# A graph-network kernel: one tile of every second super is fetched row by row over SyncE's queue

**Profile.** One profiled execution on the slowest core, in us unless ns is written; L12 is line 12 of the kernel. 1 busy time (PEld: TensorE's weight loads), 2 busy tenths in 40 slices (PEclk: granted clock), 3 DMA queues, 4 the chain that ended last, 5 costly groups with the idle time before them and its releaser, 6 DMA issues.

```text
span 6779.8 us, 119564 instructions
## 1 busy us (share of the span) xinstructions
PE 5671.4 (84%) x38344; PEld 4673.5 (69%) x38345; DVE 4295.0 (63%) x7146; ACT 3174.7 (47%) x5259; POOL 3802.1 (56%) x4021
## 2 busy tenths in 40 slices
PE   2888888888888888888768888888888888888887
PEld 1777777767777777777647777676777777777775
DVE  3766666666666666666646666666666666666665
ACT  1555445445454554544334444444544444544442
POOL 6355555555555555555455555555555555555553
PEclk7999999989988998988878898888888888888888
DMA  4111111111111111111111111111111111111110
GB/s 106 46 34 47 34 47 37 44 34 47 47 34 47 34 48 34 47 34 47 34 38 29 40 32 36 40 28 37 32 40 29 39 28 40 29 39 29 40 28 20
DMA packets 197580, 263.42 MB, mean 39 GB/s; under 512 B 95731, under 2 KB 165864, under 8 KB 184127
## 3 DMA queue, kind: packets, MB, share of 16 engines
q1 hardware_dynamic: 61809, 216.76, 9.5%
q0 software_dynamic: 128192, 33.07, 5.6%
q10 hardware_dynamic: 7026, 6.21, 0.4%
HBM read 195.83 MB, written 55.02 MB: 37 GB/s over the span
## 4 chain that ended last, share of the span: by engine, by line
PE 67%; issue 15%; another core or an unknown queue 9%; ACT 5%; DVE 2%; DVEq 0%; DMA 0%; ACTq 0%; POOL 0%; POOLq 0%; SPq 0%
PE ps_all L723 47%; PE ps_all L733 8%; PE ps_all L756 3%; PE ps_all L710 3%; PE ps_all L746 3%; ACT src_hot L604 3%; PE ps_all L777 3%; ACT src_hot L608 2%; DVE shared L1135 1%; ACT h_sb L571 0%; DVE fan L1090 0%; PE ps_all L763 0%; ACT shared L577 0%; PE ps_all L905 0%
## 5 line engine op out<-in xcount | busy, mean ns | idle before, releaser
L723 PE MATMUL ps_all<-parts,src_hot 125*128 125x400 f32 x18048 | 3875.4, 371 | 286.0 <-issue 208.6
L723 PEld LDWEIGHTS ps_all<-parts,src_hot 125*128 125x128 f32 x18048 | 3543.8, 205 | 515.7 <-issue 409.3
L536 POOL DMA_INDIRECT xg<-in_x,idx x2027 | 1919.0, 947 | 1434.0 <-issue 549.9
L536 POOL DMA_INDIRECT xg<-h_rows,idx x1979 | 1868.4, 944 | 1428.6 <-issue 526.0
L1135 DVE TENSOR_TENSOR shared<-ps_all,at_hot 128x400 f32<-128x400 f32 x2256 | 1208.4, 567 | 1920.9 <-remote 1247.9
L604 ACT ACTIVATE src_hot<-keys,neg_key 128x384 fp32r<-128x384 int16 (+1 forms) x3072 | 1617.0, 600 | 1703.4 <-remote 1127.6
L1090 DVE TENSOR_TENSOR fan<-xg,ps_all 128x1280 f32<-128x1280 f32 x784 | 1159.0, 1478 | 89.7 <-DVE xg L1143 37.1
L608 ACT ACTIVATE src_hot<-src_hot 128x1536 fp32r<-128x1536 f32 (+1 forms) x768 | 1122.2, 1461 | 72.3 <-ACT src_hot L604 3.0
L733 PE MATMUL ps_all<-fan,h_sb 128*32 128x160 f32 x12544 | 785.4, 317 | 413.7 <-issue 363.2
L1143 DVE TENSOR_REDUCE xg<-shared 128x48 f32<-128x1200 f32 (+1 forms) x768 | 1057.0, 1376 | 75.5 <-DVE shared L1135 1.4
L733 PEld LDWEIGHTS ps_all<-fan,h_sb 128*32 128x32 f32 x12544 | 383.0, 112 | 757.3 <-issue 708.5
(11 more groups left out here) (120 smaller groups left out, 1469.5 us busy)
## 6 DMA issues: line engine op xcount, KB each, us to landing
keys<-key_d SPq DMA_DIRECT2D x96, 768.0 KB
h_d<-h_sb SPq DMA_DIRECT2D x49, 1056.0 KB
h_sb<-h_d SPq DMA_DIRECT2D x49, 1056.0 KB
xg<-in_x,idx POOLq DMA_INDIRECT x2027
xg<-h_rows,idx POOLq DMA_INDIRECT x1979
ef<-in_ef_t SPq DMA_DIRECT2D x49, 420.0 KB
acc_all<-agg_t SPq DMA_DIRECT2D x1, 3161.0 KB
idx<-in_src_tiles SPq DMA_DIRECT2D x98, 32.0 KB
```

The source lines that it names most:

```text
L536: pool.indirect_dma_start(out=xg[:, buf, at, 0:C], out_offset=None, in_=rows_of, in_offset=bass.IndirectOffsetOnAxis(ap=idx[:, buf, at:at ...
L723: last = pe.matmul(ps_g[j], src_hot[0:KP, k % 2, kb, j * P:(j + 1) * P], parts[0:KP, m, kb, :], start=(kb == 0 and m == 0), stop=(kb == KB ...
```

**Old kernel.**

| | before |
|---|---|
| median of 3 runs | 6787.69 us |
| the profiled execution's own time | 6781.82 us |
| its span in the profile | 6779.8 us |
| mean granted clock of TensorE | 0.876 of full speed |
| TensorE, VectorE, ScalarE, GpSimd busy | 84%, 63%, 47%, 56% |
| GpSimd's indirect gathers | 2027 in round 0, 1979 in round 1 |
| q1, the queue of SyncE's transfers | 61809 packets, 216.76 MB |

**Computes.**

```python
w = relu(edgefeats @ fnet_w1 + fnet_b1) @ fnet_w2 + fnet_b2      # a 16x16 matrix of each edge
W = w.reshape(-1, nc, nc)
for _ in range(2):
    xj = hx[edge_src]                                            # the row of each edge's source node
    m = einsum('ei,eio->eo', xj, W)
    agg = segment_sum(m, edge_dst) * inv_deg[:, None]
    hx = gru_cell(agg, hx, ...)
out = layernorm(x + hx)
```

**Patch.** The first tile of step 7 (`SP_TILE`, tile 56 when counted from 0) is left out of GpSimd's gathers in the supers of odd number. In its place SyncE loads the 128 source numbers into registers, 32 at a time, and starts one DMA of one row (64 bytes) for each. Rows 0 to 63 are sent for in `emit` of the same super, rows 64 to 127 in `emit` of the next. The load of `keys` moves behind these rows in `emit`. VectorE's spread of step 7 waits for four more semaphores. `GT`, `BY_PE` and so TensorE's share of the tiles stay as they are.

```diff
--- before.py
+++ after.py
@@ -32,6 +32,8 @@
 LN_EPS = 1e-5
 BY_PE = ((2, 3, 3, 3, 3, 3, 3, 3), (3, 3, 3, 3, 3, 3, 3, 3))
 LEAD = 4
+SP_TILE = HT * (HPS - 1)
+REGS = 32
 OWN_OF = ((0, (0,)), (0, (1,)), (0, (2, 3)), (1, (0, 1)), (1, (2, 3)))
 LOOP_PAIRS = 7
 GT = [max(r[k] for r in BY_PE) for k in range(HPS)]
@@ -51,7 +53,7 @@
     return [(first + j, sum(GT[:k + 1]) - some + j, HT * (k + 1) - some + j) for j in range(some)]
 
 
-def gnn_program(nc, x, x_t, src_tiles, src_pe_rows, src_pe_cols, dst_rows, dst_tiles, ef_t, w1_diag, w2_io, w2_oi,
+def gnn_program(nc, x, x_t, src_tiles, src_sp, src_pe_rows, src_pe_cols, dst_rows, dst_tiles, ef_t, w1_diag, w2_io, w2_oi,
                 gates, gate_b, mix_w, out):
     N, C = x.shape
     NSUP = dst_rows.shape[0]
@@ -91,17 +93,17 @@
         whole = rnd * NSUP + par
         return whole % 2, i + (whole // 2 + 1)
 
-    def pool_places(rnd, s, k):
+    def pool_places(rnd, s, par, k):
         made = 0 if isinstance(s, int) and s == 0 else BY_PE[rnd][k]
-        return [at for at in range(k * HT, (k + 1) * HT - made) if is_real(s, at)]
+        return [at for at in range(k * HT, (k + 1) * HT - made) if is_real(s, at) and not (par == 1 and at == SP_TILE)]
 
     def landed(rnd, i, par, k):
         buf, _ = ring(rnd, i, par)
-        earlier = sum(len(pool_places(r, s, k)) for r in range(rnd) for s in range(NSUP)
+        earlier = sum(len(pool_places(r, s, s % 2, k)) for r in range(rnd) for s in range(NSUP)
                       if ring(r, s // 2, s % 2)[0] == buf)
-        usual = HT - BY_PE[rnd][k]
-        first = len(pool_places(rnd, 0, k)) - usual if par == 0 else 0
-        last = len(pool_places(rnd, NSUP - 1, k)) - usual if isinstance(i, int) and i == PAIRS else 0
+        usual = HT - BY_PE[rnd][k] - (par == 1 and k == SP_TILE // HT)
+        first = len(pool_places(rnd, 0, 0, k)) - usual if par == 0 else 0
+        last = len(pool_places(rnd, NSUP - 1, 0, k)) - usual if isinstance(i, int) and i == PAIRS else 0
         return i * (16 * usual) + 16 * (earlier + usual + first + last)
 
     def keys_use(rnd, i, par):
@@ -278,6 +280,7 @@
         s_ef = [sem(f"s_ef{k}") for k in range(2)]
         s_idx = [sem(f"s_idx{k}") for k in range(2)]
         s_xg = [[sem(f"s_xg{m}_{k}") for k in range(HPS)] for m in range(2)]
+        s_row = [[sem(f"s_row{r}_{n}") for n in range(P // REGS)] for r in range(ROUNDS)]
         s_src = sem("s_src")
         s_src_col = sem("s_src_col")
         s_staged = sem("s_staged")
@@ -422,6 +425,28 @@
                 sp.dma_start(bias[:], gate_b).then_inc(s_gru, 16)
                 sp.dma_start(mix[:], mix_w).then_inc(s_gru, 16)
 
+            def keys_of_next(rnd, i, par):
+
+                sup, (buf, _) = 2 * i + par, ring(rnd, i, par)
+                wait_pos(sp, s_src_hot, pe_total(rnd) if is_first(i, par) else pe_count(rnd, sup, 0))
+                sp.dma_start(keys[:, 1 - buf, :],
+                             key_d[bass.ds(sup + 1, 1), :].to_broadcast([P, TG * P])).then_inc(s_keys[1 - buf], 16)
+
+            def fetch_rows(rnd, s, buf, chunks):
+
+
+                rows_of = x if rnd == 0 else table2
+                for n in chunks:
+                    _, nodes = nc.values_load_multi_w_load_instructions(
+                        src_sp[bass.ds(s, 1), n * REGS:(n + 1) * REGS], engines=(mybir.EngineType.SP,),
+                        min_val=0, max_val=N - 1, skip_runtime_bounds_check_because="src numbers rows of x")
+                    if n == 0:
+                        wait_pos(sp, s_own, len(OWN_OF) * (rnd * NSUP + s - 1))
+                    for e, node in enumerate(nodes):
+                        lo = n * REGS + e
+                        sp.dma_start(xg[lo:lo + 1, buf, SP_TILE, 0:C],
+                                     rows_of[bass.ds(node, 1), :]).then_inc(s_row[rnd][n], 16)
+
             for rnd in range(ROUNDS):
                 def emit(i, par, rnd=rnd):
                     sup = 2 * i + par
@@ -447,12 +472,8 @@
                         sp.wait_ge(s_key, 1)
                         sp.dma_start(key_d.rearrange("s (h w) -> (s h) w", h=2), key_out).then_inc(s_key_d, 16)
                         sp.wait_ge(s_key_d, 16)
-                    if not is_last(i):
-                        wait_pos(sp, s_src_hot, pe_total(rnd) if is_first(i, par) else pe_count(rnd, sup, 0))
-                        sp.dma_start(keys[:, 1 - buf, :],
-                                     key_d[bass.ds(sup + 1, 1), :].to_broadcast([P, TG * P])).then_inc(
-                                         s_keys[1 - buf], 16)
                     if rnd == 0 and isinstance(i, int) and i == 0 and par == 1:
+                        keys_of_next(rnd, i, par)
                         loads_of_later()
                     if rnd == 0 and not is_first(i, par):
                         sp.wait_ge(s_relu, sup * HPS)
@@ -474,6 +495,12 @@
                             sp.wait_ge(s_parts, rnd + 1)
                         sp.dma_start(h_sb[:, buf].rearrange("p t k -> p (t k)"),
                                      h_d[bass.ds(sup, 1)].rearrange("a p w -> p (a w)")).then_inc(s_h_in[buf], 16)
+                    if par == 1:
+                        fetch_rows(rnd, sup, buf, (0, 1))
+                    elif not is_first(i, par):
+                        fetch_rows(rnd, sup - 1, 1 - buf, (2, 3))
+                    if not (is_last(i) or rnd == 0 and isinstance(i, int) and i == 0 and par == 1):
+                        keys_of_next(rnd, i, par)
                     if is_first(i, par) and rnd > 0:
                         sp.wait_ge(s_g, pe_total(rnd))
                         sp.wait_ge(s_table, 16 * NS * rnd)
@@ -532,7 +559,7 @@
                         if not (rnd == 0 and isinstance(i, int) and i == 0):
                             wait_pos(pool, s_p, (rnd * NSUP + sup) * HPS + (k - LEAD + 1))
                             pool.nop(nofuse=True)
-                        for at in pool_places(rnd, sup, k):
+                        for at in pool_places(rnd, sup, par, k):
                             pool.indirect_dma_start(
                                 out=xg[:, buf, at, 0:C], out_offset=None, in_=rows_of,
                                 in_offset=bass.IndirectOffsetOnAxis(
@@ -1087,6 +1114,9 @@
                 dve.wait_ge(s_xg[buf][k], landed(rnd, i, par, k))
                 if not is_first(i, par):
                     dve.wait_ge(s_xg_pe, pe_count(rnd, 2 * i + par, sum(BY_PE[rnd][:k + 1])))
+                if par == 1 and k == SP_TILE // HT:
+                    for n in range(P // REGS):
+                        dve.wait_ge(s_row[rnd][n], 16 * REGS * (i + 1))
                 dve.tensor_tensor(fan[:, k % 2],
                                   xg[:, buf, k * HT:(k + 1) * HT, 0:C].unsqueeze(3).to_broadcast([P, HT, C, WIN]),
                                   hot[:, k % 2].unsqueeze(2).to_broadcast([P, HT, C, WIN]),
@@ -1412,6 +1442,7 @@
         "x": lay(x),
         "x_t": lay(x_groups.reshape(GROUPS, gn, C).transpose(0, 2, 1).reshape(P, gn)),
         "src_tiles": lay(src_p.transpose(0, 2, 1).reshape(NSUP * P, TPS)),
+        "src_sp": lay(src_p[:, SP_TILE]),
         "src_pe_rows": lay(src_pe.reshape(2 * NSUP, TG * P // 2)),
         "src_pe_cols": lay(src_pe.transpose(2, 0, 1).reshape(P, NSUP * TG)),
         "dst_rows": lay(dst_p.reshape(NSUP, SE)),
```

**Predicted.** It took TensorE, busy 84% of the span, to bound the kernel. The gather saved almost nothing and SyncE's added loads and rows just fit, so the sum was zero to a few us a pair: 6,800 us, range 6,740 to 7,060.

**Effect.** New time over old: 1.1045, so slower.

| | before | after |
|---|---|---|
| median | 6789.0 us (10 runs) | 7498.14 us (10 runs, 7489.87 to 7521.57) |
| ratio | | 1.1045, 95% interval 1.1021 to 1.1068 |
| the profiled execution's own time, its span | 6781.82, 6779.8 us | 7465.4, 7463.3 us |
| mean granted clock of TensorE | 0.876 | 0.861 |

The kernel became 709 us slower, 14.8 us in each of the 48 pairs of supers.

What follows compares the result with a forecast made beforehand.

Steps and rivals of the forecast that it cites:

- TensorE sets the pace: In the supers, TensorE is busy 84% of the span and its matmuls fill most of the chain that ended last.
- A gather less: On GpSimd, in every second super: saves 0.94 us busy and 0.30 us gap, 60 us over 48, almost nothing of the end.
- A register load of 0.3 us: On SyncE's queue: a load takes 0.305 us from SBUF, estimated about the same from DRAM; 32 x 0.3 a batch.
- Without their waits I estimate 0.5: On SyncE's queue: issues stand 0.60 to 0.63 us apart, estimated at 0.5 without their waits; 32 x 0.5 a batch.
- The wait for the own sums: On SyncE's queue, before the first half of the rows: TensorE's own sums end 27.6 us into the super.
- The second half: Rows 64 to 127 on SyncE's queue: take 51 us, wanted by VectorE's spread at 63 us, so it just fits.
- The rival it named: SyncE's rows cost more, keys land at 88 us, some 12 late per pair: 7,370 or 7,080 us; slower by over 1% 0.39.

**Why the prediction was wrong.**

It forecast no change (6,800 us, at most 7,060) and the kernel takes 7,498 us, 10.4% more. The main cause: SyncE's queue became a serial loop over each pair of supers that is longer than the work of the pair. The 128 row DMAs stand 0.78 us apart on average, as GpSimd's gathers slow their issue from 0.40 us, and half of them stand behind a wait of 22 us for the buffer to come free. With half as many row DMAs, each filling two rows, and order, waits and register loads kept, the kernel is only 1.25% above the one before.

- **"TensorE sets the pace", and TensorE's and VectorE's work stays.** The work stayed. The pace went to SyncE's queue, which holds 39% of the chain that ended last after the change and 0% before. TensorE's waits for the hots that ScalarE makes out of the keys rose from 68.2 to 619.5 us, and those for VectorE's spread from 43.8 to 523.7 us.
- **A gather less takes "almost nothing of the end".** Wrong. It was read from the waits: GpSimd waits for TensorE, and almost nobody waits for a gather. With 47 gathers left out and nothing in their place the kernel is 0.72% faster, 48 us. With four of five gathers left out it is 24.8% faster. In the traces the cost shows as issue gaps on TensorE and as a lower granted clock (0.876 with all gathers, 0.979 with one in five), and not as a wait for a gather.
- **A register load of 0.3 us.** Too dear. 32 registers come in one load of 3.32 us behind a pointer load of 1.09 us, 4.4 us where 9.6 were counted.
- **"Without their waits I estimate 0.5" for an issue.** The step that failed. Where no gather runs it is 0.40 us, where GpSimd's gathers follow one another 0.88 us, on average 0.78 us. The estimate was taken from three issues that follow one another, and carried to 64 in a row, through stretches in which GpSimd gathers. With four of five gathers left out the average falls to 0.42 us. In one odd super of round 1 the first half takes 58.5 us, one register load among it, where 16 + 9.6 + 16 = 42 us were summed, and the keys go out 80.8 us into the super and not at 69. Over round 1 the median is 78 us, over round 0 82 us.
- **The wait for the own sums (TensorE's last products that read the old rows in the buffer) at 27.6 us.** Right in kind: it stands in the loop. With the wait taken out, the rows sent to a place that nothing reads and the tile gathered by GpSimd again, the kernel takes 7,015.8 us, and 7.1 of the 10.4 points are gone. The wait ended at 22 to 24 us in the median, 4 to 6 us earlier than summed.
- **The second half "takes 51 us and is wanted at 63, so it just fits".** It took some 56 us. But the moment at which it is wanted is not fixed either: after the late keys, the last spread of that super was ready 47.7 us in, as the engines make good a part of the delay. So a pair pays at both places, 18 us of wait for the keys on ScalarE (883.5 us over 48 pairs), part of which TensorE absorbs, and some 11 us at the spread.
- **The rival it named,** a dearer row with late keys, 7,370 us if nothing is absorbed, was the right mechanism in part. It sent for the keys at 83 us, near the 80.8 us measured, but two errors cancel in that by luck: it put 0.61 us for an issue, which is too little, and 16 us for a load of 32 registers, which is too much. It had the keys as the one place of loss. With the keys moved ahead of the rows again the kernel still takes 7,422.6 us, 9.4% above before, as the same lateness comes out at the spread. The range excluded this outcome although the text had worked it out.

That the row DMAs fill the pair can be seen from the medians of the odd and the even supers of round 0: 24.1 us to the first row, 57.3 us for the 64 rows and a load, 5.6 us to the next emit; there 7.6 us to the first row, 49.3 us for 64 rows and a load, 7.0 us for landing, last spread and end of the super. The sum is 150.9 us, and a pair of that round takes 150.6 us in the median, where it took 134.4 before.

**What to carry to other kernels.**

Price a queue of many small issues by its pace while the other engines are at work, and add up the whole loop (wait, loads, issues, landing, last reader, next start) against the period of the work. Where it is longer, another order within the queue only moves the loss: here it gave back 1.1 of 10.4 points. The Trainium skill, "DMA: Bandwidth & Descriptors", section "Issuing engines are not separate DMA queues", says that starting DMAs on several engines saves only sequencer time. Here it was sequencer time that was spent: one gather of 0.95 us and a 0.30 us gap on GpSimd became 128 issues and four loads, about 116 us of SyncE (the 57.3 and 49.3 us above, and two more loads of 4.4 us). And before an engine is called free because nobody waits for it, take a part of its work away and measure.

**What the runs showed of the hardware.**

- Where indirect gathers follow one another on GpSimd every 1.25 us, instructions of SyncE and TensorE come slower. SyncE's row issue goes from 0.40 us in the median to 0.88 us on average, and of its register operations for the rows (29 to 37 ns in the median over the span) one in ten takes some 0.7 us. TensorE shows gaps of up to some 1.2 us before single matmuls that wait for nothing. Lone gathers, one a step, do little: with them the rows that fall beside a gather stand 0.47 us apart on average, 0.40 in the median. Whether it is the making of descriptors, the transfers or something else of the gathers was not tried.
- Four of five gathers left out took a kernel that TensorE seemed to bound from 6781.2 to 5103.8 us, TensorE's busy share from 84% to 96% and its mean granted clock from 0.876 to 0.979.
- Gaps on TensorE are followed by a lower granted clock. In the kernel before, after 8.45 us in which TensorE was busy for 3.46 us in single matmuls, 24 matmuls of L723 took 6.95 us at a mean granted clock of 0.63, a mix of its two levels of 1.2 and 2.4 GHz. A little later 24 of the same line took 4.62 us at 1.00, the level of 2.4 GHz.
